# Cross-attention and expert FFN on one core: v's product and its copy at head step 12 instead of 11

**Profiler page.** How to read it: one execution, slowest core, us unless ns; L and a number is a source line. 1 busy time by engine, 2 the same in 40 slices (tenths; PEclk the granted TensorE clock), 3 DMA queues, 4 the chain that set the end, 5 groups by cost and what they waited for, 6 DMA issues and landing times. The chain is left out here.

```text
span 1283.6 us, 34888 instructions
## 1 busy us (share of the span) xinstructions
PE 1237.6 (96%) x10458; PEld 1021.7 (80%) x10458; DVE 769.3 (60%) x2413; ACT 673.0 (52%) x1573; POOL 674.1 (53%) x1039
## 2 busy tenths in 40 slices
PE   7899999999999999999999998999999999999997
PEld 6667777777777777777777666999999999999996
DVE  3668989989899898998989886112112112111111
ACT  4367677676776767677676662332322323323322
POOL 5346676676766667666676635333433433434322
PEclk9999999999999999999999999999999999999999
DMA  7356565665656656566664547999999999999992
GB/s 192 100 146 179 142 176 154 176 175 148 176 152 169 174 159 170 160 165 165 165 177 133 143 142 239 263 311 311 321 329 337 336 331 327 326 321 327 319 298 54
DMA packets 402902, 275.58 MB, mean 215 GB/s; under 512 B 25952, under 2 KB 388192, under 8 KB 402848
## 3 DMA queue, kind: packets, MB, share of 16 engines
q1 hardware_dynamic: 390560, 256.01, 70.4%
q0 software_dynamic: 12288, 18.88, 6.5%
HBM read 221.88 MB, written 52.43 MB: 214 GB/s over the span
## 5 line engine op out<-in xcount | busy, mean ns | idle before, releaser
L960 DVE TENSOR_REDUCE mx<-sm_ps 128x2 f32<-128x512 f32 x512 | 340.1, 682 | 38.2 <-PE sm_ps L498 35.1
L832 ACT ACTIVATE prob<-st_ps 128x512 f32<-128x512 f32 x512 | 296.5, 595 | 51.8 <-PE st_ps L508 44.0
L1365 POOL DMA_INDIRECT out<-prob,idx x64 | 101.9, 1592 | 250.4 <-DVE prob L1169 209.4
L498 PE MATMUL sm_ps<-k_stack,q_stack 96*128 96x256 bf16 x1024 | 198.7, 275 | 13.8 <-DVE mx L960 9.7
L508 PE MATMUL st_ps<-q_stack,k_stack 98*128 98x256 bf16 x1024 | 196.1, 273 | 1.9 <-DVE mx L960 0.6
L899 ACT ACTIVATE prob<-st_ps,b1c 128x128 f32<-128x128 f32 x256 | 73.1, 368 | 159.1 <-PE st_ps L740 159.1
L899 ACT ACTIVATE prob<-sm_ps,b1c 128x128 f32<-128x128 f32 x256 | 73.0, 369 | 157.4 <-PE sm_ps L740 157.4
L521 PE MATMUL av_ps<-prob,v_ones 128*32 128x256 f32 x2048 | 137.6, 386 | 0.0
L498 PEld LDWEIGHTS sm_ps<-k_stack,q_stack 96*128 96x128 bf16 x1024 | 80.5, 98 | 68.8 <-DVE mx L960 29.0
L1153 DVE TENSOR_SCALAR pick<-picks 128x128 fp32r (+1 forms) x64 | 14.5, 227 | 195.4 <-PE wd_ps L754 97.7
L740 PEld LDWEIGHTS sm_ps<-prob,w1r 128*128 128x128 f32 x1024 | 119.3, 192 | 2.4 <-DVE prob L1151 0.8
(11 more groups left out here) (195 smaller groups left out, 2264.1 us busy)
## 6 DMA issues: line engine op xcount, KB each, us to landing
w1r<-in_L_ffn_w SPq DMA_DIRECT2D x64, 1024.0 KB, 7.1
w2r<-in_L_ffn_w SPq DMA_DIRECT2D x128, 512.0 KB, 5.7
q_dram<-q_parts SPq DMA_DIRECT2D x32, 384.0 KB, 2.8
k_dram<-k_parts SPq DMA_DIRECT2D x32, 384.0 KB, 3.2
q_stack<-q_dram SPq DMA_DIRECT2D x64, 192.0 KB, 3.3
k_stack<-k_dram SPq DMA_DIRECT2D x64, 192.0 KB, 3.3
rows_dram<-rows SPq DMA_DIRECT2D x32, 320.0 KB, 2.5
xb<-in_x SPq DMA_DIRECT2D x32, 256.0 KB, 3.6
```

What stands on the lines that cost most here:

```text
L498: last = mm(sm_ps[h % 2][:, t], q_stack[p][0:ROWS, h, t * P:(t + 1) * P], k_stack[p][0:ROWS, h, :], start=True, stop=True)
L832: nc.scalar.activation(prob[quad % 2][:, s % 4], st_ps[s % 2][:], ACT.Exp, scale=float(HD) ** -0.5).then_inc(prob_s, 1)
L960: v.tensor_reduce(mx[b1_.parity][:, :, s], sm_ps[s % 2][:], AX.X, ALU.max).then_inc(mx_s, 1)
L1365: g.indirect_dma_start(out_rows[:, :], bass.IndirectOffsetOnAxis(ap=idx[r][:], axis=0), y[r % YS], None, compute_op=ALU.add).then_inc(y_ou ...
```

**Timings so far.**

- time, median of 3: 1280.18 us (1278.53 to 1281.86)
- the profiled execution: its own time: 1285.92 us
- the profiled execution: span: 1283.6 us
- TensorE, matmul: busy: 1237.6 us (96%)
- VectorE: busy: 769.3 us (60%)
- ScalarE: busy: 673.0 us (52%)
- GpSimd: busy: 674.1 us (53%)
- from 150 to 700 us (550 us): TensorE, VectorE busy: 540.25 us, 496.41 us
- the same stretch: ScalarE, GpSimd busy: 390.07 us, 369.67 us

**Reference program.**

```python
x = x + _L0_xattn_ref(_layernorm(x), ctx_768, q_w, q_b, kv_w, kv_b, proj_w, proj_b)
x = x + _L0_ffn_ref(_layernorm(x), gate_w, gate_b, w1, b1, w2, b2)

# in _L0_xattn_ref
q = (x @ q_w + q_b).reshape(B, N, H, hd).transpose(0, 2, 1, 3)
kv = (cond @ kv_w + kv_b).reshape(B, condN, 2, H, hd)
k = kv[:, :, 0].transpose(0, 2, 1, 3)
v = kv[:, :, 1].transpose(0, 2, 1, 3)
attn = softmax(einsum('bhnd,bhmd->bhnm', q * scale, k))
out = einsum('bhnm,bhmd->bhnd', attn, v)
return out.transpose(0, 2, 1, 3).reshape(B, N, C) @ proj_w + proj_b
```

**Modification.** In TensorE's program v's ten matmuls (two tiles of tokens, five passes each) stand behind the scores of step 12 instead of step 11, and in ScalarE's program the copy of the result into `v_ones` stands behind the exponential of step 12 instead of step 11. The waits, operands and all other instructions are the same.

```diff
@@ TensorE
-                    if s == 11 and b1_.valid:
+                    if s == 12 and b1_.valid:
                         wait(pe, neg2_s, b1_.n * 2 + 1)
                         for t in range(NT):
                             last = product(wa_ps[:, t], c_parts[b1_.parity], wv, slice(t * P, (t + 1) * P), slice(0, D), V_PASSES)
                         last.then_inc(v_p, 1)
```

**Forecast.** The prediction took whichever of TensorE and VectorE ends last around steps 11 and 12 to bound attention. 1.35 - 0.6 = 0.75 us per iteration, times 29, gives 22 us over 1280: 1302 us, between 1291 and 1313.

**Outcome.** New time over old: 1.0205, so slower.

The changed kernel took 1304.99 us (median of 4 runs, 1304.47 to 1308.94) against 1281.02 us for the kernel before in the same comparison, which is 24.0 us slower. The ratio on record is 1.0205, with an interval from 1.0185 to 1.0224; the two medians alone divide to 1.0187.

The account below looks back on a forecast made before the run.

Parts of the forecast that it names:

- VectorE's maxima end the wait, and the product was a filler: Steps 11 to 12: scores of step 12 start no earlier, TensorE idles about 1.3 us, then runs v's product.
- The sum, 0.75 us an iteration times 29 = 22 us: Attention part: 1.35 us of product less 0.6 us given back stays per iteration, over about 29 iterations.
- three waits: TensorE's waits after step 12's scores start, expected to give back 0.15, 0.18 and up to 0.3 us per iteration.
- the maxima of step 13: TensorE's 0.15 us wait on row maxima ahead of step 13, which the moved product was to cover.
- the wait for GpSimd's normalised x: TensorE's wait ahead of the next iteration, expected to give back up to 0.3 us.
- The third term: TensorE's wait on the rows ahead of the transposes, expected to give back 0.18 us per iteration.
- The 29 iterations: Attention iterations in which VectorE is this full, about 29, each expected to lose 0.75 us.
- VectorE follows the delay instead of hiding it: Early in an iteration VectorE already waits for TensorE's scores, 14.7 us in 19 iterations, so it follows the delay.
- The way to no loss: VectorE's chain alone sets the period and TensorE catches up at steps 0 and 1; time stays at 1280 us.

**Why the prediction was right, and which of its terms were not.**

The main cause, stated outright: before the change v's product ran while TensorE had to wait for VectorE's row maxima of step 10 anyway. The change took it out of that wait and put it behind it. With the idle gap filled by matmuls on zeros, so that only the wait and the product behind it were left, the kernel took 1301.84 us against 1279.62 for the kernel before, which is 22.2 us of the 24.0 us. The rest goes with TensorE's clock, which falls in some iterations behind the new gap: 3.2 us by the two medians with and without the filling (1304.99 - 1301.84), or 1.8 us when each kernel is taken against the kernel before in its own comparison (24.0 - 22.2).

**VectorE's maxima end the wait, and the product was a filler.** The prediction said that the scores of step 12 would start no earlier, with about 1.3 us of idle TensorE ahead of them. This held: 1.72 us from the last scores of step 11 to the first of step 12, as against 1.73 before, and 1.33 us of it idle. It is shown by intervention too: with 0.98 us of VectorE's statistics (0.74 and 0.24 us) moved behind the maxima, the kernel with the product in step 12 fell to 1281.42 us, while the same move in the kernel before gained only 3.8 us. Those 3.8 us are a net figure, as TensorE then waits 0.31 us for maxima at step 0.

**The other explanation, the order on ScalarE** (the copy of v one step later, and the exponentials around it moved), falls: with only the copy moved to step 12 the kernel took 1278.98 us, the time of the kernel before (1279.62 us).

**The sum, 0.75 us an iteration times 29 = 22 us.** The prediction took 1.35 us for the product and let three waits give back 0.15, 0.18 and 0.3 us; these are 0.63 us, so 0.72 us would stay, which it rounded to 0.75. The traces show 0.73 us (23.20 - 22.47). That they agree is partly luck, as two terms were mis-sized in opposite directions. The first is the product with what the maxima of step 13 give back, 1.35 - 0.15 = 1.20 us. From the scores of step 12 to those of step 13 it is 1.62 us after (426.67 to 428.29) and 0.59 us before (410.41 to 411.00), so it is 1.03 us. The second is the wait for GpSimd's normalised x, from which up to 0.3 us was to come back. The profiled execution that the prediction was read from did have that wait, but it was an execution of 1285.92 us, 5.7 us over the median; a second profile of the same kernel, 1278.1 us long, shows none, with iterations 22.47 instead of 22.76 us apart. So in the usual course nothing comes back there. The third term, 0.18 us on the rows ahead of the transposes, measured 0.24 us: from the scores of step 13 to the transposes it is 412.79 - 411.00 = 1.79 us before and 429.84 - 428.29 = 1.55 us after. Together 1.03 - 0.24 = 0.79 us; from the transposes to the next scores of step 12 the changed kernel is 0.05 us shorter (20.04 against 20.09 us), which leaves the 0.73 us but for rounding. The 29 iterations were an estimate and near: with the gap filled the expert part begins 820.30 - 798.24 = 22.06 us later than in the second profile of the kernel before, which is 30 times 0.73 us.

**VectorE follows the delay instead of hiding it.** Right: from 200 to 620 us its wait for scores went from 14.7 us in 19 iterations (13.0 us in the second profile) to 29.5 us in 18. The way to no loss that the prediction named, that VectorE's chain alone sets the period and TensorE catches up early in the next iteration, did not come about but for the 0.05 us.

**What the prediction left out** is the clock. In the trace of the changed kernel the granted clock falls to half behind 4 of 20 such gaps, all 20 of them 1.32 to 1.35 us long; v's product then takes 2.2 to 2.5 us instead of 1.41, and the iteration 1.5 us more. With the gap filled, the clock stood at 1.00 from 200 to 680 us and the time was 3.2 us shorter. All four runs with the gap filled (at most 1302.36 us) are below all four without (at least 1304.47), but the two sets come from different comparisons and the intervals of their ratios (1.0185 to 1.0224 and 1.0151 to 1.0198) overlap, so the size of the gain is less sure than the fall itself. The forecast of 1302 us thus met the time without these falls of the clock, 1301.84 us; what they add, up to the measured 1304.99 us, had no term in the sum. Why the clock fell behind some of these equal gaps and not behind others stays open.

The Trainium skill's "TensorE: Matmul & The Clock Gate", Part 1, says that a monitor gates the clock between two states, 1.2 and 2.4 GHz, by how busy the engine has been recently. The trace agrees: the granted clock is 1.00 or, from 498 to 500 us, 0.50, and from 200 to 680 us it no longer fell once the gap was filled with matmuls that compute nothing.

**What to carry to other kernels.**

In a hand-made pipeline, before a piece of work is moved, ask what ran beside it: if it stood in a wait that another engine ends, moving it behind that wait frees nothing and adds most of its length. Read that from the idle time ahead of the next instruction and its releaser: a wait of only 0.17 us for VectorE right behind a 1.4 us product meant here that the product just fitted into the wait, not that the wait was small. And compare the profiled execution's own time with the median before taking a small wait from its rows: here 1285.92 us stood against 1280.18, and the 0.3 us an iteration were in that execution alone.

**What the runs showed of the hardware.**

Two executions of one program took two courses. In the first profile of the kernel before, GpSimd's instruction at L1223, on two elements a partition, took 1.01 us beside VectorE's comparison at L1046, where it takes 0.19 us in the second profile. The timeline of the first:

```profile
414.86 1.01 POOL L1223 TENSOR_SCALAR rstd<-mv 128x2 f32<-128x2 f32 x1
414.87 0.95 DVE L1046 TENSOR_TENSOR hot_slot<-pos,iota 128x768 bf16<-128x768 f32 x1
...
415.96 0.70 POOL L1225 TENSOR_TENSOR rstd<-rstd,power 128x2 f32<-128x2 f32 x1
...
418.03 0.42 PEld L582 LDWEIGHTS wa_ps<-ident,xn 128*128 128x128 f32 x4 [0.31 <-POOL xn L1229]
```

It began at 414.86, 0.01 us before VectorE's comparison of two tensors, and ended with it. In the second profile L1223 was through in 0.19 us and the comparison met the next instruction instead: L1225 took 1.28 us instead of 0.70. The first meeting costs 0.82 us and the second 0.58, and the difference ends in TensorE's wait for x. From 200 to 680 us the first meeting is in 20 of 21 iterations of the first profile and in none of the second. In the one other iteration of the first profile (L1223 at 460.38 us) L1223 took 0.19 us and L1225 1.28, and TensorE's wait for x was missing, but the iteration was only 0.12 us shorter and the next one was as before; so what keeps a course going stays open. In the changed kernel, where the comparison began 0.11 us ahead of L1225 (429.33 and 429.44), L1225 took 1.40 us and ended 0.56 us after the comparison; in the second profile of the kernel before it ended 0.55 us after it. That the comparison holds GpSimd up is read from these rows; no run took the comparison away. The Trainium skill's "SBUF — State Buffer", section "SBUF: two separate sides", says that VectorE and GpSimd share a pair of ports, that a VectorE instruction with two inputs in SBUF contends for them with a GpSimd instruction that reads SBUF, and that whichever starts first holds them for its whole length. The rows agree that one waits for the other's end, as the instruction on two elements lasted until the comparison had ended; on who comes first they do not, as by the recorded starts GpSimd's was 0.01 us ahead.
